# A graph-attention kernel on one core: slot order rebuilt on all engines, a leaky ReLU ahead of one exponential, the first residual kept in PSUM

## The edit

The merging of two exponentials (one for each slope of the leaky ReLU) by a maximum on VectorE goes. In its place ScalarE applies the leaky ReLU in place (Prelu, one pass for each node tile, between the GELUs of a slot), and one exponential, which also sums its row. Both tables are now asked for with a probe: that of the exponential behind the last GELU, that of GELU at the slot's end. The tile y1 goes: the first residual, its statistics and the first affine step stay in the PSUM bank of the aggregation, so feed waits for h instead of y1. VectorE makes all eight low halves of the hidden layer, two of which GpSimd made. The second norm's first pair moves into the unit's own slot and its second pair to the start of the next one, so a unit ends one slot earlier (51 slots instead of 52); aggregation, spread, dots, scores, the first norm and the transposes of h have new places. GpSimd's list and the loads and stores are put in the order of the new slots (not shown).

```diff
-POOL_LO = (2, 5)
-AGG_AFTER = (2, 3, 7, 7)
+AGG_AFTER = (2, 3, 4, 5)
+SPREAD_AFTER = 3
...
+        def acc(t):
+            return ps_acc[t // 2][:, t % 2 * D:(t % 2 + 1) * D]
...
-            def exps(u, pair):
-                if pair == 0:
-                    act.wait_ge(shifted, u.at + UNIT)
-                    if u.has_before():
-                        act.wait_ge(turned, u.at)
-                for t in (2 * pair, 2 * pair + 1):
-                    nc.scalar.activation(prob[:, t, :], score[:, t, :], ACT.Exp, bias=shift_pos[:, t:t + 1])\
-                        .then_inc(exped, steps(1, 2 * NT))
-                for t in (2 * pair, 2 * pair + 1):
-                    act.wait_ge(exped, u.at + steps(2 * pair + t + 1, 2 * NT))
-                    nc.scalar.activation(score[:, t, :], score[:, t, :], ACT.Exp, bias=shift_neg[:, t:t + 1],
-                                         scale=SLOPE).then_inc(exped, steps(1, 2 * NT))
+            def leaky(u, t):
+                act.wait_ge(scored, u.at + steps(t + 1, NT))
+                nc.scalar.activation(score[:, t, :], score[:, t, :], ACT.Prelu, bias=s_i[:, t:t + 1],
+                                     alpha=SLOPE).then_inc(leaked, steps(1, NT))
+            def load_exp_table(u):
+                act.wait_ge(gelu_ready, u.at)
+                nc.scalar.activation(gelu_probe[:, :], zero_col[:, :], ACT.Exp).then_inc(exp_ready, UNIT)
+            def exps(u):
+                act.wait_ge(shifted, u.at + UNIT)
+                if u.has_before():
+                    act.wait_ge(turned, u.at)
+                    act.wait_ge(recip_set, u.at)
+                for t in range(NT):
+                    act.wait_ge(leaked, u.at + steps(t + 1, NT))
+                    nc.scalar.activation(prob[:, t, :], score[:, t, :], ACT.Exp, bias=shift[:, t:t + 1],
+                                         accum_out=denom[:, t:t + 1]).then_inc(prob_set, steps(1, NT))
...
             def load_gelu_table(u):
-                if u.has_before():
-                    act.wait_ge(gelu_ready, u.at)
+                act.wait_ge(exp_ready, u.at + UNIT)
                 nc.scalar.activation(gelu_probe[:, :], zero_col[:, :], ACT.Gelu).then_inc(gelu_ready, UNIT)
-            def slot(old, prev, u, v, w):
-                if old and last(old) and not u:
-                    normalize3(old, 0)
-                    normalize3(old, 1)
+            def slot(prev, u, v, w):
                 if u and u.first_of_layer() and u.layer > 0:
                     weight_hi(2 * u.layer + 1)
                 if v:
...
                 for k in range(FT):
                     if u:
                         gelu(u, k)
+                        hidden_hi(u, k)
                     if v and k == 0:
                         prob_hi(v, 2)
                         prob_hi(v, 3)
-                    if u and k > 0:
-                        hidden_hi(u, k - 1)
-                    if w and w.layer == 0 and k == 2:
+                    if prev and k == 0:
+                        normalize2(prev, 1)
+                    if w and w.layer == 0 and k == 3:
                         mask(w)
-                    if prev and k in (3, 4):
-                        normalize2(prev, k - 3)
-                    if u and old and last(old) and k in (2, 6):
-                        normalize3(old, k // 4)
-                if u:
-                    hidden_hi(u, FT - 1)
+                    if w and 4 <= k:
+                        leaky(w, k - 4)
+                    if prev and last(prev) and k in (4, 6):
+                        normalize3(prev, (k - 4) // 2)
+                    if w and k == 6:
+                        split_x(w)
                 if v and v.is_first():
                     weight_hi(1)
                 elif v and v.first_of_layer():
                     weight_hi(2 * v.layer)
                 if w:
-                    split_x(w)
-                    for pair in range(NP):
-                        exps(w, pair)
+                    load_exp_table(w)
+                    exps(w)
                 if w and w.is_first():
                     weight_hi(0)
                 if v:
                     h_hi(v, 0)
                     h_hi(v, 1)
-                    load_gelu_table(v)
+                if u:
+                    normalize2(u, 0)
+                if w:
+                    load_gelu_table(w)
...
-                    pe.wait_ge(y1_set, next_unit.at + steps(2 * pair + 2, NT))
+                    pe.wait_ge(h_set, next_unit.at + steps(2 * pair + 2, NT))
                 cols = slice(t * P, (t + 1) * P)
-                terms = [(g, w, k) for k in VEC_LO + list(POOL_LO)
+                terms = [(g, w, k) for k in range(FT)
                          for g, w in ((hid_hi, w2_hi), (hid_hi, w2_lo), (hid_lo, w2_hi))]
                 for n, (g, w, k) in enumerate(terms):
                     if t == 0 and n % 3 == 0:
-                        if k in POOL_LO:
-                            pe.wait_ge(hid_lo_pool, u.at + steps(POOL_LO.index(k) + 1, len(POOL_LO)))
-                        else:
-                            pe.wait_ge(hid_lo_vec, u.at + steps(k + 1, FT))
+                        pe.wait_ge(hid_lo_set, u.at + steps(k + 1, FT))
                     mm = nc.tensor.matmul(ps_acc[pair][:, half * D:(half + 1) * D], g[:, k, cols], w[:, k, :],
                                           start=(n == 0), stop=(n == len(terms) - 1))
...
-                    if w and k == 5:
+                    if w and k == SPREAD_AFTER:
                         spread_sj(w)
                 if u:
                     feed(u, 0, v)
                     feed(u, 1, v)
-                    feed(u, 2, v)
                 if v:
                     turn_h(v, 0)
                     turn_h(v, 1)
                 if u:
+                    feed(u, 2, v)
                     feed(u, 3, v)
...
                 dve.wait_ge(scored, u.at + UNIT)
-                v_.tensor_tensor(top[:, :], row_max[:, :], s_i[:, :], ALU.add).then_inc(shifted, steps(1, 4))
-                dve.wait_ge(shifted, u.at + steps(1, 4))
-                v_.scalar_tensor_tensor(out=top_leaky[:, :], in0=top[:, :], scalar=SLOPE, in1=top[:, :],
-                                        op0=ALU.mult, op1=ALU.max).then_inc(shifted, steps(1, 4))
-                dve.wait_ge(shifted, u.at + steps(2, 4))
-                v_.tensor_tensor(shift_pos[:, :], s_i[:, :], top_leaky[:, :], ALU.subtract)\
-                    .then_inc(shifted, steps(1, 4))
-                v_.scalar_tensor_tensor(out=shift_neg[:, :], in0=s_i[:, :], scalar=SLOPE, in1=top_leaky[:, :],
-                                        op0=ALU.mult, op1=ALU.subtract).then_inc(shifted, steps(1, 4))
-            def probs(u, t):
-                dve.wait_ge(exped, u.at + steps(t + 3 + 2 * (t // 2), 2 * NT))
-                v_.scalar_tensor_tensor(out=prob[:, t, :], in0=prob[:, t, :], scalar=1.0, in1=score[:, t, :],
-                                        op0=ALU.mult, op1=ALU.max, accum_out=denom[:, t:t + 1])\
-                    .then_inc(prob_set, steps(1, NT))
+                v_.scalar_tensor_tensor(out=top[:, :], in0=row_max[:, :], scalar=-1.0, in1=s_i[:, :],
+                                        op0=ALU.mult, op1=ALU.subtract).then_inc(shifted, steps(1, 2))
+                dve.wait_ge(shifted, u.at + steps(1, 2))
+                v_.scalar_tensor_tensor(out=shift[:, :], in0=top[:, :], scalar=SLOPE, in1=top[:, :],
+                                        op0=ALU.mult, op1=ALU.min).then_inc(shifted, steps(1, 2))
...
-                    v_.scalar_tensor_tensor(out=y1[:, t, :], in0=ps_acc[pair][:, half * D:(half + 1) * D],
-                                            scalar=recip[:, t:t + 1], in1=x_res[:, t, :],
+                    v_.scalar_tensor_tensor(out=acc(t), in0=acc(t), scalar=recip[:, t:t + 1], in1=x_res[:, t, :],
...
-                    v_.scalar_tensor_tensor(out=h[:, t, :], in0=y1[:, t, :], scalar=mv1[:, t, 0:1],
+                    v_.scalar_tensor_tensor(out=acc(t), in0=acc(t), scalar=mv1[:, t, 0:1],
                                             in1=g1_bc[:, u.layer, :], op0=ALU.subtract, op1=ALU.mult)\
                         .then_inc(centered1, steps(1, NT))
                 for t in (2 * pair, 2 * pair + 1):
                     dve.wait_ge(centered1, u.at + steps(t + 1, NT))
-                    v_.scalar_tensor_tensor(out=h[:, t, :], in0=h[:, t, :], scalar=rstd1[:, t:t + 1],
+                    v_.scalar_tensor_tensor(out=h[:, t, :], in0=acc(t), scalar=rstd1[:, t:t + 1],
                                             in1=beta1_bc[:, u.layer, :], op0=ALU.mult, op1=ALU.add)\
                         .then_inc(h_set, steps(1, NT))
...
-            def slot(old, prev, u, v, w):
-                if old and last(old) and not u:
-                    moments(at_last(old), 1, y3_set, x_first(old), stats3, mv3, moments3)
+            def slot(prev, u, v, w):
+                if prev:
```

(159 more changed lines are left out.)

18 lines of the change are left out of this document (4 added, 14 removed).

## The computation

```python
for l in range(3):
    si = x @ attn_w[l, :d]; sj = x @ attn_w[l, d:]
    scores = si[:, :, None] + sj[:, None, :] + attn_b[l]
    scores = jnp.where(scores >= 0, scores, 0.2 * scores)
    scores = jnp.where(mask, scores, -jnp.inf)        # adjacency plus self loops
    attn = jax.nn.softmax(scores, axis=-1)            # 512 x 512
    agg = jnp.einsum('bij,bjd->bid', attn, x)
    h = layernorm(x + agg, g1[l], beta1[l])
    ff = jax.nn.gelu(h @ W1[l] + b1[l]) @ W2[l] + b2[l]   # 256 -> 1024 -> 256
    x = layernorm(h + ff, g2[l], beta2[l])
out = layernorm(x_input + x)
```

## The kernel as it stood

| what | value |
|---|---|
| time, median of 3 runs | 1862.8 us |
| profiled execution, time | 1853.99 us |
| profiled execution, span | 1852.2 us |
| TensorE matmul busy | 1583.8 us (86%) |
| VectorE busy | 1636.9 us (88%) |
| ScalarE busy | 1198.9 us (65%) |
| GpSimd busy | 1192.4 us (64%) |
| granted TensorE clock, mean | 0.965 of full speed |
| chain that ended last, by engine | DVE 34%, issue 25%, PE 20%, ACT 13%, POOL 6% |

### One profiled run, no edit

How to read it: one execution, slowest core, us unless ns; L and a number is a source line. 1 busy time by engine, 2 the same in 40 slices (tenths; PEclk the granted TensorE clock), 3 DMA queues, 4 the chain that set the end, 5 groups by cost and what they waited for, 6 DMA issues and landing times.

```text
span 1852.2 us, 35149 instructions
## 1 busy us (share of the span) xinstructions
PE 1583.8 (86%) x10560; PEld 1420.9 (77%) x10560; DVE 1636.9 (88%) x4016; ACT 1198.9 (65%) x1908; POOL 1192.4 (64%) x1570
## 2 busy tenths in 40 slices
PE   2799889988998899889888999888988888888894
PEld 2688878887787788777887888777877777777784
DVE  5899998999999899988998899889999989999973
ACT  4567767776766666656665666666676666666653
POOL 3456655665665666645564566566787777878787
PEclk9899999999999999999999999999999999999997
DMA  5422232223222211121112111211112112121211
GB/s 190 141 71 81 69 126 80 70 80 115 80 70 85 76 69 47 62 76 47 47 46 92 46 47 47 98 63 58 69 58 92 58 58 81 58 92 58 71 45 46
DMA packets 72927, 137.16 MB, mean 74 GB/s; under 512 B 7200, under 2 KB 44960, under 8 KB 72736
## 3 DMA queue, kind: packets, MB, share of 16 engines
q1 hardware_dynamic: 72736, 134.90, 21.4%
HBM read 101.33 MB, written 33.55 MB: 73 GB/s over the span
## 4 chain that ended last, share of the span: by engine, by line
DVE 34%; issue 25%; PE 20%; ACT 13%; POOL 6%; DVEq 1%; DMA 0%; ACTq 0%; POOLq 0%; SPq 0%
PE ps_hid L726 9%; PE ps_turn L740 6%; DVE prob L886 6%; DVE score L865 4%; DVE hid_lo L954 4%; DVE dot_junk L853 4%; ACT score L595 3%; ACT prob L590 3%; DVE dot_junk L856 3%; ACT L590 3%; PE ps_acc L791 2%; DVE h L938 2%; POOL h_b L463 2%; ACT hid_hi L639 2%; DVE ht_lo L945 1%
## 5 line engine op out<-in xcount | busy, mean ns | idle before, releaser
L791 PE MATMUL ps_acc<-w_hi,hid_hi 128*128 128x256 f32 x1536 | 440.0, 286 | 18.2 <-DVE hid_lo L954 18.1
L791 PE MATMUL ps_acc<-w_hi,hid_lo 128*128 128x256 f32 x1536 | 432.3, 281 | 0.0
L791 PE MATMUL ps_acc<-w_lo,hid_hi 128*128 128x256 f32 x1536 | 432.3, 281 | 0.0
L632 ACT ACTIVATE hid<-ps_hid,b_col 128x512 f32<-128x512 f32 x384 | 263.5, 686 | 215.4 <-PE ps_hid L726 215.4
L436 POOL TENSOR_TENSOR var<-mv,eps_t 128x2 f32<-128x2 f32 x224 | 69.3, 309 | 439.5 <-DVE mv L922 438.7
L726 PE MATMUL ps_hid<-ht_hi,w_hi 128*128 128x512 f32 x768 | 324.1, 422 | 0.0
L726 PE MATMUL ps_hid<-ht_hi,w_lo 128*128 128x512 f32 x768 | 312.2, 407 | 0.0
L726 PE MATMUL ps_hid<-ht_lo,w_hi 128*128 128x512 f32 x768 | 312.0, 406 | 0.0
L791 PEld LDWEIGHTS ps_acc<-w_hi,hid_hi 128*128 128x128 f32 x1536 | 293.2, 191 | 24.0 <-DVE hid_lo L954 24.0
L954 DVE TENSOR_TENSOR hid_lo<-hid,hid_hi 128x512 fp32r<-128x512 f32 x288 | 227.5, 790 | 75.3 <-ACT hid_hi L639 74.8
L791 PEld LDWEIGHTS ps_acc<-w_lo,hid_hi 128*128 128x128 f32 x1536 | 293.2, 191 | 0.0
(11 more groups left out here) (66 smaller groups left out, 3938.7 us busy)
## 6 DMA issues: line engine op xcount, KB each, us to landing
adj_t<-in_adj SPq DMA_DIRECT2D x16, 1024.0 KB, 7.0
x_mid<-x_new SPq DMA_DIRECT2D x32, 512.0 KB, 3.0
no_edge<-masks SPq DMA_DIRECT2D x32, 512.0 KB, 4.1
x_t<-x_mid SPq DMA_DIRECT2D x32, 512.0 KB, 3.9
x_res<-x_mid SPq DMA_DIRECT2D x32, 512.0 KB, 4.8
x_t<-in_x SPq DMA_DIRECT2D x16, 512.0 KB, 6.2
masks<-no_edge SPq DMA_DIRECT2D x16, 512.0 KB, 3.0
x_res<-in_x SPq DMA_DIRECT2D x16, 512.0 KB, 7.0
```

Of the source, the lines that this page charges most:

```text
L632: nc.scalar.activation(hid[:, k % G_RING, :], ps_hid[k % F1_BANKS][:, :], ACT.Gelu, bias=b1_col[:, u.layer, k:k + 1]).then_inc(hid_set, st ...
L791: mm = nc.tensor.matmul(ps_acc[pair][:, half * D:(half + 1) * D], g[:, k, cols], w[:, k, :], start=(n == 0), stop=(n == len(terms) - 1))
```

## On the chip

New time over old: 1.1244, so slower.

The changed kernel took 2093.64 us (median of 4 runs, 2092.88 to 2095.22) against 1862.29 us before: a ratio of 1.1244, interval 1.1224 to 1.1263. It is 231 us slower.

The account below looks back on a forecast made before the run. The bound was a loop of VectorE's 24 us up to the last low half and TensorE's 9.5 us behind it, 34.3 us with handovers; times 48, plus about 45 us of fill and drain, 1,690 us, between 1,630 and 1,785 us.

Parts of the forecast that it names:

- VectorE's work: VectorE's busy time over the whole kernel, forecast to fall to about 1,400 us, 29 us a unit.
- some 60 were expected: Gain expected over both affine passes on VectorE with the residual in PSUM: some 60 us.
- the 790 ns counted on: Time for each of 96 low halves given back to VectorE, 76 us in all.
- eight table loads a unit: ScalarE's leaky pass needing its own table: 1.283 us a load, about 1,960 us in all; chance of slower 0.08.
- about 24 of its 29 us ahead of the last low half: VectorE's work in a slot, from the last feed's result to the last low half: about 24 us.
- three feeds, 72 matmuls at 0.12 us, plus the transposes of h, 9.5 us: TensorE's work still to come behind the last low half in each slot: 9.5 us.
- 0.8 us for handovers: Handovers between engines in each slot's loop, raising it from 33.5 to 34.3 us.
- the prediction's loop: VectorE's work up to the last low half, then TensorE's feeds and transposes, with handovers: 34.3 us a slot.
- the sum of 1,690 us: Forecast time of the whole kernel: 34.3 us times 48, plus about 45 us of fill and drain.
- the 45 us that it counted: Fill and drain of the pipeline, with one slot fewer: about 45 us.

## Review

### Why the prediction was wrong

**The main cause.** The change put the leaky passes between the GELUs of ScalarE's list, where each waits for a score that VectorE makes late in its own list; and VectorE, for its next low half, waits for the GELU behind that pass. The split of x, which sets off GpSimd's pass over x, stands behind them too. So the last low half of the hidden layer, for which TensorE's second product waits, comes late in each slot. With the leaky passes moved behind the last GELU, and nothing else changed, the kernel took 1916.6 instead of 2093.6 us: 177 of the 231 us lost. With the passes left in place but reading a constant, so that they wait for nothing, it took 1922.8 us: the wait costs, not the work.

ScalarE goes through its list in order: a GELU whose matmuls had ended at 1024.39 us began at 1028.42 us, behind two leaky passes, another GELU and a split of x. The Trainium skill says the same of these engines (TensorE: Matmul & The Clock Gate, "Architectural detail: the array is 16× 32×32, not 1× 128×128": "ACT/DVE are strict FIFO"); the trace agrees by those 4.0 us.

**Right: VectorE's work.** It was forecast to fall from 1,636.9 to about 1,400 us and fell to 1,434.1 us. The maximum over the two exponentials is gone, 219.3 us. The two steps of the first norm's affine pass fell from 774 to 485 and from 741 to 474 ns, 108 us together where some 60 were expected; they now read one input from PSUM and also stand elsewhere in the list, and how much each of the two gave was not tried. The low halves cost more than the 790 ns counted on, 924 ns on average.

**Right: no table for the leaky pass.** The way to a slower time that the prediction named, eight table loads a unit, did not come: 47 and 48 loads, two a unit. The kernel became slower by another way.

**Wrong: the loop was summed from VectorE's list alone.** The prediction took VectorE's work ahead of the last low half for the time up to its end, and put the waits on ScalarE there at nothing. The step that failed is "about 24 of its 29 us ahead of the last low half", and behind it "three feeds, 72 matmuls at 0.12 us, plus the transposes of h, 9.5 us"; with 0.8 us for handovers that made 34.3 us. A slot of the middle layer, from one second residual of VectorE (1003.10 us) to the next (1044.02 us), took 40.9 us: 28.4 us up to the end of the last low half (1031.55) and 12.5 us behind it. Of the 28.4 us VectorE was busy for 24.7, near the forecast 24; for the other 3.7 us it stood still, 3.4 of them waiting for a high half of ScalarE. VectorE's list by itself was not the bound: with its second affine pass, 1.66 us a slot, moved behind the last low half, the kernel took 2092.1 us, no difference.

**Wrong: TensorE's matmuls at 0.12 us behind a wait.** After it had stood still for 1.25 us, run three matmuls and stood still for 3.18 us, its granted clock was 0.54 of full on average over the next 5.5 us, 0.50 in the first half of it, which is the lower level of 1.2 GHz, and its matmuls came 0.21 us apart. With matmuls of a zero tile put into the wait, the clock stayed at 1.00 and the kernel took 2029.7 us. So 64 us of the 231 lost came back with the clock alone; they are a part of what the earlier low half gives back, not a sum beside it. The Trainium skill has the gate as two-valued, half rate for an idle array and full rate for a busy one (TensorE: Matmul & The Clock Gate, "What's actually happening"); the 0.50 here agrees.

**Where the forecast gain was.** The 54 us that the kernel stays behind after the leaky move, and the gain, hang on the same low half. A split of x on ScalarE stands ahead of the last GELU, and it sets off GpSimd's pass over x. With the leaky passes and the second affine pass moved, the last low half began beside that pass and took 1.97 us, where one without it takes 0.69; in every kernel with the split in its old place it ended 0.54 to 0.56 us behind the pass, so an earlier start gained next to nothing (6.5 us). With the leaky passes, the second affine pass and this split all behind the last low half or its GELU, the kernel took 1773.1 us, 0.9535 of before, with the work of the change whole. Its middle-layer slot is 33.9 us, where the prediction's loop was 34.3 us. That is in part luck: the 23.6 us up to the end of the last low half meet the forecast 24 us with the second affine pass, 1.66 us, moved out of them. What the sum of 1,690 us still lacked, 83 us, are 53 us in the slots of the last layer, 37.3 us each, and the first ones of the second and third layer, 42.6 us each, which it took to be like the others, and 30 us of fill and drain beyond the 45 us that it counted. How much the split alone gives, with the second affine pass in its old place, was not tried; nor was what it gives by freeing the last GELU apart from what it gives by moving GpSimd's pass.

### What to carry to other kernels

Where two engines hand tiles to each other and each works down a list, walk both lists together: a pass that waits for the other engine must not stand ahead of a pass that the other engine waits for. Put work whose result is needed late (a leaky pass for the next unit, a split of x) behind the last link of that chain, even if its engine idles there now. A falling busy time on the busiest engine is a gain only as far as the loop through all engines gets shorter; sum that loop, and add what TensorE's clock loses behind each wait.

### What the hardware showed that was not expected

- TensorE's waits cost more than their length: behind 1.25 and 3.18 us of standing still, with three matmuls between, 27 matmuls took 5.50 us at a granted clock of 0.54, where with the waits largely filled by other matmuls 27 took 3.30 us at 1.00.
- A low half, both of whose inputs lie in SBUF, took 0.69 us without GpSimd, and 1.97 us beside GpSimd's pass over x in a slot of the middle layer. In the six kernels where the two meet, it ended 0.54 to 0.56 us behind the pass, whether it took 1.30, 1.64 or 1.97 us. So, as an estimate from these times, only some 0.14 of its 0.69 us got done beside the pass, however long it lay there.
- An affine step that reads one input from PSUM was not slowed by the same pass: in the kernel of 1773.1 us, two that ran wholly beside it took 0.43 us each, as without it.
